# A two-layer transformer stack with two mixtures of experts: norm, router and experts in one block, running counts by one scan, and plain gathers in the self attention

**Profile.** How to read it: one execution, slowest core, us unless ns; L and a number is a source line. 1 busy time by engine, 2 the same in 40 slices (tenths; PEclk the granted TensorE clock), 3 DMA queues, 4 the chain that set the end, 5 groups by cost and what they waited for, 6 DMA issues and landing times. The chain is left out here.

```text
span 2051.0 us, 38220 instructions
## 1 busy us (share of the span) xinstructions
PE 1777.1 (87%) x13228; PEld 1107.1 (54%) x13228; DVE 972.4 (47%) x1896; ACT 650.5 (32%) x1181; POOL 519.4 (25%) x623
## 2 busy tenths in 40 slices
PE   5984848999999925899958999987978999999987
PEld 5872421222222213788846777763434457888876
DVE  5566967888888535122213545544664311111111
ACT  3561322766677711322211111111221102222211
POOL 1001344244444401222223332210010212333332
PEclk9996976999999966899988999997999999999999
DMA  3004879588776258343333221203315117485662
GB/s 126 21 31 169 283 232 164 106 130 126 128 125 97 35 143 284 104 163 126 115 82 55 46 41 36 41 17 128 123 55 167 41 51 206 112 255 138 163 135 36
DMA packets 139040, 237.70 MB, mean 116 GB/s; under 512 B 24224, under 2 KB 70488, under 8 KB 137808
## 3 DMA queue, kind: packets, MB, share of 16 engines
q1 hardware_dynamic: 91696, 149.16, 28.9%
q0 software_dynamic: 26336, 61.85, 13.5%
q10 hardware_dynamic: 20928, 25.70, 3.6%
HBM read 166.17 MB, written 69.83 MB: 115 GB/s over the span
## 5 line engine op out<-in xcount | busy, mean ns | idle before, releaser
L1880 PEld LDWEIGHTS moe_gu_ps<-moe_xsT,moe_wgu 128*128 128x128 f32 (+1 forms) x3104 | 358.7, 187 | 44.0 <-issue 42.9
L1880 PE MATMUL moe_gu_ps<-moe_xsT,moe_wgu 128*128 128x128 f32 (+1 forms) x3104 | 361.8, 276 | 4.9 <-issue 4.2
L957 DVE TENSOR_REDUCE xatt_neg_max<-xatt_s_ps 128x1 f32<-128x512 f32 x512 | 318.6, 684 | 83.5 <-PE xatt_s_ps L883 83.2
L1025 ACT ACTIVATE xatt_probs<-xatt_s_ps 128x1024 f32<-128x1024 f32 x256 | 251.0, 1020 | 107.6 <-PE xatt_s_ps L900 87.8
L883 PE MATMUL xatt_s_ps<-xatt_k,xatt_q 102*128 102x512 bf16 x512 | 186.7, 406 | 44.2 <-DMA xatt_v<-v_aug 29.3
L2076 DVE TENSOR_TENSOR moe_act_t<-moe_gate,moe_gu_ps 128x128 f32<-128x128 f32 (+1 forms) x194 | 55.5, 287 | 276.1 <-ACT moe_gate L1940 276.1
L1888 PE MATMUL moe_y_ps<-moe_wd,moe_act_t 128*128 128x512 f32 (+1 forms) x388 | 181.5, 599 | 5.5 <-DVE moe_act_t L2076 5.5
L1940 ACT ACTIVATE moe_gate<-moe_gu_ps 128x128 f32<-128x128 f32 (+1 forms) x194 | 53.6, 276 | 387.9 <-PE moe_gu_ps L1880 387.9
L900 PE MATMUL xatt_s_ps<-xatt_q,xatt_k 105*128 105x512 bf16 x512 | 153.6, 383 | 1.7 <-issue 0.9
L883 PEld LDWEIGHTS xatt_s_ps<-xatt_k,xatt_q 102*128 102x128 bf16 x512 | 41.3, 98 | 206.8 <-DVE xatt_neg_max L957 114.6
L2081 DVE TENSOR_SCALAR moe_y<-moe_y_ps,moe_slot_weight 128x512 f32 x77 | 57.8, 751 | 185.0 <-PE moe_y_ps L1888 164.9
(11 more groups left out here) (255 smaller groups left out, 2475.0 us busy)
## 6 DMA issues: line engine op xcount, KB each, us to landing
moe_wd<-in_moe_w_down SPq DMA_DIRECT2D x24, 512.0 KB, 7.5
moe_wgu<-in_moe_w_gate SPq DMA_DIRECT2D x16, 704.0 KB, 4.7
moe_wgu<-in_moe_w_up SPq DMA_DIRECT2D x16, 704.0 KB, 6.4
y_rows<-moe_y POOLq DMA_DIRECT2D x38, 256.0 KB
v_aug<-xproj_v_out POOLq DMA_DIRECT2D x8, 1024.0 KB, 5.9
xatt_v<-v_aug SPq DMA_DIRECT2D x32, 256.0 KB
moe_xn<-moe_ln_xn ACTq DMA_DIRECT2D x8, 1024.0 KB, 4.4
k_parts<-xproj_part ACTq DMA_DIRECT2D x16, 384.0 KB, 6.7
```

The lines of the kernel that those rows point to most:

```text
L957: nc.vector.tensor_reduce(neg_max[g % 2][:, j:j + 1], s1_ps[:, bank], AX.X, ALU.max, negate=True).then_inc(max_done, 1)
L1025: nc.scalar.activation(probs[:, u % 4], s2_ps[:, u % 2], ACT.Exp).then_inc(exp_done, 1)
L1880: mm = nc.tensor.matmul(gu_ps[0:size, m, g * P:(g + 1) * P], wgu[s][:, g, c, at:at + size], xsT[:, c], start=(c == 0), stop=(c == DC - 1))
```

**Old kernel.**

- time, median of 3: 2058.14 us (2057.36 to 2058.99)
- the profiled execution: 2052.64 us, its span 2051.0 us
- busy: PE / DVE / ACT / POOL: 1777.1 / 972.4 / 650.5 / 519.4 us

**Computes.**

```python
N, D = 2048, 512
x = x + rg_lru(ln(x))                                   # sublayer 1
x = x + cross_attention(ln(x), ctx, mask)               # 2: softmax(q k) v, 8 batches
def moe(x, router, gate, up, down, bias, E):            # top 2 of E experts
    scores = x @ router
    probs = softmax(scores)
    idx = top_k(scores + bias, 2)                       # layer 0: no bias
    w = probs[idx] / sum(probs[idx])
    return sum_k w[k] * (silu(x @ gate[idx_k]) * (x @ up[idx_k])) @ down[idx_k]
x = x + moe(ln(x), ..., E=8)                            # 3: F = 256
x = x + causal_self_attention(ln(x))                    # 4: over 8 positions, 16 heads
x = x + channel_attention(ln(x), ctx, ctx)              # 5
x = x + moe(ln(x), ..., bias, E=16) + swiglu(ln(x), shared_weights)   # 6: F = 352
```

**Modification.** Five parts:

- Cross attention: the four DMAs that spread the denominators are issued by SyncE, between its loads, no longer by ScalarE.
- Mixtures: the norm, the transposes and the router share one block with the experts. The rows of x are loaded two tiles at a time, router scores of one lot of four tiles stand between the transposes of the next, and the fold follows per lot. Weight loads no longer wait for the norm's end.
- Routing: scores are read in PSUM; the softmax is not divided by its sum (the two weights are divided by theirs in any case); the weights are worked out after the counts; the 16 additions that count tokens tile by tile become one scan over a layout by expert; products for both choices are one instruction each.
- Mixture 0 stores as many result tiles as there are, not an even number.
- Self attention: both rows of a token are gathered plainly into buffers, and VectorE adds them to x (two additions a tile); the gathers run four tiles ahead at the most.

```diff
 # cross attention
+                def spread_sums(b, s):
+                    sp.wait_ge(out_read, 1 + GROUPS * (b + 1))
+                    for h in range(GROUP):
+                        row = ROW_TILE * h + HD
+                        sp.dma_start(den[ROW_TILE * h:ROW_TILE * (h + 1)],
+                                     total[s][row:row + 1].rearrange("p g (j c) -> p (g j) c", c=GROUPS * D // ROW_TILE)).then_inc(sums_loaded, 16)
...
                             load(b + ahead_b, ahead_g, (GROUPS * s + g + LOADED) % SLOTS)
                         if first:
                             continue
+                        if g == 0:
+                            spread_sums(b - 1, 1 - s)
                         if g == 1:
                             spread_inverses(b - 1)
...
-                    if g == GROUPS - 1:
-                        act.wait_ge(out_read, 1 + GROUPS * (b + 1))
-                        act.wait_ge(inv_stored, 16 * b)
-                        act.sem_inc(act_seen, 1)
-                        for h in range(GROUP):
-                            row = ROW_TILE * h + HD
-                            act.dma_start(den[ROW_TILE * h:ROW_TILE * (h + 1)],
-                                          total[s][row:row + 1].rearrange("p g (j c) -> p (g j) c", c=GROUPS * D // ROW_TILE)).then_inc(sums_loaded, 16)
 # self attention
-                    dve.wait_ge(x_ready, n + 1)
+                    for c in range(TOP):
+                        dve.wait_ge(gathered[c][s], 8 * (n - s + 2))
+                        if c > 0:
+                            dve.wait_ge(x_summed, TOP * n + c)
+                        nc.vector.tensor_tensor(tile(n), tile(n), result[c][s][:], ALU.add).then_inc(x_summed, 1)
+                    dve.wait_ge(x_summed, TOP * (n + 1))
+                    dve.sem_inc(sums_seen, 1)
                     nc.vector.bn_stats(stats[:], tile(n)).then_inc(stats_done, 1)
...
-                def gather(n, c):
-                    if n >= STEPS:
-                        return
-                    if c > 0:
-                        pool.wait_ge(gathered[c - 1][n % 2], 16 * (n // 2 + 1))
+                def gather(n):
+                    if n > 1:
+                        pool.wait_ge(x_summed, TOP * (n - 1))
                         pool.sem_inc(gather_seen, 1)
-                    pool.indirect_dma_start(x[:, n * D:(n + 1) * D], None, y_rows[:, :],
-                                            bass.IndirectOffsetOnAxis(ap=pos[:, c, n:n + 1], axis=0),
-                                            compute_op=ALU.add).then_inc(gathered[c][n % 2], 16)
+                    for c in range(TOP):
+                        pool.indirect_dma_start(result[c][n % 2][:], None, y_rows[:, :],
+                                                bass.IndirectOffsetOnAxis(ap=pos[:, c, n:n + 1], axis=0)).then_inc(gathered[c][n % 2], 16)
...
                 for n in range(STEPS):
-                    gather(n + 3, 1)
-                    gather(n + 4, 0)
                     if n + FIRST < STEPS:
-                        tile_ready(n + FIRST)
+                        power(n + FIRST, n % 2)
+                    if n + 4 < STEPS:
+                        gather(n + 4)
                     pool.wait_ge(xn_done, n + 1)
                     pool.sem_inc(xn_seen, 1)
                     nc.gpsimd.tensor_tensor(tile(n), tile(n), bd[:], ALU.add).then_inc(based, 1)
 # mixtures, SyncE
-        normalized_transpose(nc, name + "_ln", ...)
+                if x_in is not None:
+                    sp.dma_start(x_tiles[:, 0:2], x_rows[:, 0:2]).then_inc(x_in_tiles[0], 16)
+                sp.dma_start(ident[:], IDENT).then_inc(router_loaded, 16)
+                if x_in is not None:
+                    for i in range(1, NT // 2):
+                        sp.dma_start(x_tiles[:, 2 * i:2 * i + 2], x_rows[:, 2 * i:2 * i + 2]).then_inc(x_in_tiles[i], 16)
+                sp.dma_start(fold[:], FOLD).then_inc(router_loaded, 16)
+                sp.wait_ge(rw_zeroed, 1)
+                sp.dma_start(rw[:, :, 0:E], router_w.rearrange("(c p) e -> p c e", p=P)).then_inc(router_loaded, 16)
...
 # mixtures, TensorE
-                pe.wait_ge(loaded, 16 * LOADS)
+                pe.wait_ge(router_loaded, 16 * 3)
+                for i in range(LOTS):
+                    for j in range(LOT):
+                        transpose_xn(i, j)
+                        if i > 0 and j == 1:
+                            scores(i - 1)
+                    if i > 0:
+                        folded(i - 1)
+                scores(BLOCKS - 1)
+                folded(BLOCKS - 1).then_inc(logit_full, 1)
...
 # mixtures, VectorE
+                statistics(0)
+                for i in range(LOTS):
+                    if i + 1 < LOTS:
+                        statistics(i + 1)
+                    normalize(i)
                 dve.wait_ge(loaded, 16 * LOADS)
+                link(nc.vector.tensor_tensor(tri[:], tri[:], ones[:], ALU.subtract))
                 dve.wait_ge(logit_full, 1)
-                link(nc.vector.tensor_copy(logit[:], r_ps[:, 0:NT * E].rearrange("p (t e) -> p t e", t=NT)))
-                link(nc.vector.tensor_reduce(most[:], logit[:], AX.X, ALU.max))
-                nc.vector.tensor_tensor(key[:], logit[:], by_token(most[:]), ALU.subtract).then_inc(shift_done, 1)
-                dve.wait_ge(exp_done, 1)
-                link(nc.vector.tensor_reduce(most[:], prob[:], AX.X, ALU.add))
-                link(nc.vector.reciprocal(most[:], most[:]))
-                link(nc.vector.tensor_tensor(prob[:], prob[:], by_token(most[:]), ALU.mult))
...
-                    link(nc.vector.tensor_tensor(pick[:], prob[:], chosen[k][:], ALU.mult))
-                    link(nc.vector.tensor_reduce(weight[k][:], pick[:], AX.X, ALU.add))
...
-                link(nc.vector.memset(before[:, 0], 0.0))
-                for t in range(1, NT):
-                    link(nc.vector.tensor_tensor(before[:, t], before[:, t - 1], both[:, t - 1], ALU.add))
-                nc.vector.tensor_tensor(count[:], before[:, NT - 1], both[:, NT - 1], ALU.add).then_inc(both_done, 1)
+                flat = [ap[:].rearrange("p e t -> p (e t)") for ap in (before, carry, both)]
+                nc.vector.tensor_tensor_scan(*flat, 0.0, ALU.mult, ALU.add).then_inc(both_done, 1)
...
 # mixture 0, GpSimd, the last stores
+                if by_slot is not None:
+                    with pool.Fori(CERTAIN, tiles_in_all) as n:
+                        scatter(n, n & 1, None)
+                    pool.wait_ge(scattered, 16 * tiles_in_all)
+                    pool.sem_inc(seen_pool, 1)
+                    return
```

More of the change, by code:

```diff
@@ L1175, in self_attend @@
         FIRST = 2
-        x_ready = st.sem("x_ready")
+        x_summed = st.sem("x_summed")
+        sums_seen = st.sem("sums_seen")
+        result = [[st.sb(f"result{c}_{s}", [P, D]) for s in range(2)] for c in range(TOP)]
         gathered = [[st.sem(f"gathered{c}_{s}") for s in range(FIRST)] for c in range(TOP)]
@@ L1793, in _ @@
                     load_expert(e)
+                if by_slot is not None:
+                    for i in range((A - CERTAIN + 1) // 2):
+                        sp.wait_ge(x_in_tiles[i], 16)
+                    sp.sem_inc(seen_sp, 1)
+                    sp.dma_start(by_slot[0][CERTAIN * P:A * P].rearrange("(a p) d -> p a d", p=P),
+                                 x[:, 0:(A - CERTAIN) * D].rearrange("p (a d) -> p a d", d=D)).then_inc(rows_stored, 16)
                 sp.wait_ge(bounds_done, 1)
@@ L1805, in _, with transpose_xn, scores @@
                 pe.sem_inc(y_done, 1)
-                pe.wait_ge(loaded, 16 * LOADS)
-                for b in range(BLOCKS):
+                def transpose_xn(i, j):
+                    n = LOT * i + j
+                    pe.wait_ge(xn_done, n + 1)
+                    if n > 1:
+                        pe.wait_ge(xnT_read, n - 1)
+                    for c in range(DC):
+                        mm = nc.tensor.transpose(y_ps[:, j % 2, c * P:(c + 1) * P], xn[i % 2][:, j, c * P:(c + 1) * P],
+                                                 ident[:])
+                    mm.then_inc(xnT_full, 1)
+                def scores(b):
+                    pe.wait_ge(xnT_read, LOT * (b + 1))
                     if b > 1:
@@ L1815, in _, with folded @@
                     mm.then_inc(lt_full, 1)
[L1816 to L1821, removed]
+                def folded(b):
+                    pe.wait_ge(lt_done, b + 1)
+                    for t in range(JT * b, JT * (b + 1)):
+                        mm = nc.tensor.matmul(r_ps[:, t * E:(t + 1) * E], logits_t[:, t * P:(t + 1) * P], fold[:],
+                                              start=True, stop=True)
+                    return mm
+                pe.wait_ge(router_loaded, 16 * 3)
[8 more added lines that the diff above has]
+                folded(BLOCKS - 1).then_inc(logit_full, 1)
                 def shared_up(b, m):
@@ L1856, in _ @@
```

(25 more changed lines are left out.)

154 lines of the change are left out of this document (95 added, 59 removed).

**Predicted.** TensorE was taken to bound cross attention, self attention and both expert loops, the norm and small VectorE instructions the stretches ahead of the loops. Terms −14 − 18 − 8 − 6 + 6 = −40 took 2058 to 2018 us, range 2003 to 2036.

**After the run.** Faster: a run takes 1.1% less time than it did.

| | before | after |
|---|---|---|
| time, median | 2057.75 us (2056.93 to 2058.99, 4 runs) | 2036.05 us (2033.62 to 2038.56, 4 runs) |
| the profiled execution | 2052.64 us, span 2051.0 us | 2034.35 us, span 2032.7 us |
| busy: PE / DVE / ACT / POOL | 1777.1 / 972.4 / 650.5 / 519.4 us | 1774.1 / 974.9 / 650.8 / 501.3 us |

The ratio is 0.9894, with a 95% interval of 0.9877 to 0.9911: the changed kernel is 21.7 us, about 1.1%, faster. The spans of the two profiled executions differ by 18.3 us. The direction is as forecast; the forecast of 40 us was almost twice what came, and 2036.05 us is the very end of the forecast range of 2003 to 2036.

What follows compares the result with a forecast made beforehand.

Steps and rivals of the forecast that it cites:

- Cross attention, −14 us: Cross attention: moving ScalarE's four DMA issues gives back at most 2.5 us, counted as 2 us, seven times: −14.
- The routing chain of mixture 0, −7 us: Mixture 0, scores to one-hots, 17.7 us: some 20 of about 50 links go, 15 count additions among them; −7.
- Ahead of the scores −7 us: Mixture 0 before the router scores: scores between the transposes and the missing meeting of engines give −7 us.
- −1 us by a smaller first load: Mixture 0, ahead of the scores: the smaller first load gives −1 us.
- The store that is left out, −3 us: End of mixture 0: dropping the extra store gives −3 us.
- Mixture 1, −8 us up to the start of the shared expert: Mixture 1: shorter routing is hidden behind full TensorE; only the shared expert's start, waiting for the exponential, moves: −8 us.
- −6 us for the first tile: Self attention: first tile waits 13.51 us for two serial accumulating gathers; plain ones bring it 6 us sooner.
- +6 us for the steps: Self attention steps: two additions before every norm, less a faster last norm instruction, net about +0.4 us, 14 times: +6.
- The rival: Self attention: additions and slowed gathers hold TensorE 3 us a step, 48 us over 16 steps, about 2066 us; slower: 0.03.

**Why the size of the gain was missed and the direction was right.**

The kernel became faster by 21.7 us mainly because ScalarE no longer issues the four DMAs that spread each batch's denominators. With only those issues put back on ScalarE the kernel took 2047.58 us, 11.5 us more than the 2036.05 us of the change; they hold ScalarE for 2.44 us in each of seven batches, and TensorE then waited up to 1.7 us for a small copy that ScalarE makes behind them, 11.0 us in all. Without them that wait is gone. The forecast gained about 40 us, and the 2036.05 us reached are the very end of its range of 2003 to 2036. What was missing is mostly one step: the 8 us expected in the head of mixture 0 (from its first load of x to the reading of the router scores) became a loss of about 2 us, as stores of normed rows, slowed by the weight loads that now run beside them, hold up the norm.

Step by step, as the prediction had it:

- **Cross attention, −14 us, from one group of 14.12 us among groups of 11.65: 2 us, seven times.** Right in the mechanism and nearly in the size. The sublayer's last update of x came 12.5 us earlier, of which 0.9 us arose ahead of its first group's output. A batch gained 1.6 us and not 2, since the group behind the long one had been a short one, 11.12 us instead of 11.96.
- **The routing chain of mixture 0, −7 us, by about 20 of 50 links less.** Right: from scores to one-hots 17.7 us became 10.9, with 35 instructions of VectorE instead of 64. The count of tokens, 15 dependent additions before, is one scan of 0.42 us.
- **Ahead of the scores −7 us, by interleaving and by the meeting of engines that is gone, and −1 us by a smaller first load.** This is the step that failed. The smaller first load did bring its 1 us (first statistics 3.8 us after the first issue, 4.8 before). But from the first load to the reading of the scores the mixture took 42.1 us instead of 40.1, where 32 had been forecast. The prediction asked what the change removes and not what the removed order had kept apart. In the old order the weights were loaded only after the norm, from 31.4 us after the first load of x on; in the new one SyncE goes on to them while rows are still normed and stored, from 12.0 us on. The DMA share rose from 0.79 and 0.60 to 1.03 and 1.06 (402 GB/s), the store of 1 MB of normed rows took 9.9 us to land instead of 4.4 (medians over both mixtures), and the norm, which has two buffers, waited 6.97 + 3.03 us for the third and the fourth lot. Two experiments show that this is the cause, each from its side. With four buffers and nothing else changed the head took 36.7 us and the kernel 2030.16 us (2028.98 to 2030.69). With two buffers and the weight loads held back the store let go of its buffer after 4.3 us instead of 10.8, and the head took 37.2 us.
- **This part of the forecast would have been too high without the waits, too.** Even with four buffers the head gained 3.4 us over the kernel before, not 8. One piece is that the router's weights come late, behind all of x: loaded ahead of it, they gave 1.7 us. The other is that scores between the transposes give nothing: with all scores behind all transposes the head of mixture 0 was 1.1 us shorter, that of mixture 1 1.2 us longer. What four buffers leave of the gain (4.5 us with the scores behind the transposes) comes from the shared block and the smaller first load. The combination of early router weights and four buffers was not run, so it stays open whether 32 us can be reached.
- **The store that is left out, −3 us.** Right: from the last result on VectorE to the self attention's first gather 15.5 us became 12.4, with one store fewer behind that result.
- **Mixture 1, −8 us up to the start of the shared expert.** Less than half: 3.7 us (from 37.2 to 33.5 us after the first statistics), and 2.7 to 3.4 us by the four other traces with the same code there. The norm waits 2.91 + 2.28 us for its stores in the same way. Holding the weights back took those waits away, and the scores came 3.6 us sooner, but then the shared expert waited 5.34 us for its own weights and began no sooner. Here the early loads cost at one place what they give at the other.
- **The shared expert from its start on.** Not in the prediction: its first 32 matmuls took 16.76 us instead of 15.45, at a granted clock of 0.82 instead of 0.90 of full speed in their first 15.6 us (means of stretches at the two levels, 1.2 and 2.4 GHz). So 1.3 us of the earlier start were lost again. Behind that the mixture lost 1.8 us more, which was not taken apart. In all six kernels that put scores between transposes, mixture 1 took 497.5 to 498.0 us from the start of the shared expert to the end; with all scores behind the transposes it took 495.7, against 494.5 before the change. So most of this loss goes with the interleaved order; by what way stays open.
- **Self attention, −6 us for the first tile, +6 us for the steps (0.4 us in each of 14).** The direction of both was right; the first was too large, and the second came out at its number partly by luck. The first tile's statistics began 9.2 us after the first gather instead of 12.9, a gain of 3.7: the second row of the tile still arrived 2.1 us after the first had been added. The 15 intervals between the additions to x took 280.3 us instead of 274.1. The two additions come before every norm, and TensorE waited for the norm's output 14 times, 12.1 us in all. But an ordinary step grew by only 0.25 us (18.67 instead of 18.42), 2.7 us over eleven of them. Two late steps grew by 1.2 us each: there GpSimd has no gather left to issue, its own addition runs beside the norm again, and the norm's last instruction takes 1.49 us and not 0.55. The last interval grew by 1.15 us (17.5 instead of 16.4), and that is not of this part: in the other five kernels with plain gathers it took 15.4 to 16.7 us. From the first gather to the 15th addition the plain gathers took 308.3 to 309.7 us in six traces, the accumulating ones 307.8 and 307.9 in two. So this part of the change costs about 1.5 us; the difference of the times with the accumulating gathers put back, 1.6 us, is inside their scatter.
- **The rival, 3 us a step in the self attention and 2066 us.** It did not come about; an ordinary step grew by 0.25 us, the two worst by 1.2 us.

In sum: 12.5 + 0.9 − 1.9 + 6.8 + 3.0 + 3.7 − 6.2 − 1.1 + 3.7 − 3.1 = 18.3 us, the difference of the two spans. The forecast's terms were 14 + 8 + 7 + 3 + 8 + 6 − 6 = 40. The largest gap is that of mixture 0's head, 10 of the 22 us between the sums; mixture 1's start adds 4, what followed it 3, the first tile of the self attention 2, and smaller losses the rest.

On the slow stores the Trainium skill, in "DMA: Bandwidth & Descriptors", section "Issuing engines are not separate DMA queues", says that DMAs started by different engines run on the same 16 DMA engines and interleave, so that issuing from several engines saves issue time only. Both halves agree with this case: the stores issued by ScalarE slowed from 4.4 to 9.9 us beside loads issued by SyncE, and moving the denominators' issues to SyncE saved ScalarE their 2.44 us of issue time.

On the norm's instruction, the Trainium skill, in "GPSIMD Engine Reference", section "Specifications", says that GpSimd shares its SBUF interfaces with VectorE, which contend when VectorE's instruction is in a mode with two ports or has two inputs in SBUF. The traces do not show the mode, but the contention: the same instruction takes 1.50 us beside GpSimd's addition to the tile (1.26 us long) and 0.55 us where that addition starts only after it.

**What to carry to other kernels.**

When a change lets a bulk load start earlier, look in the window where it will now run for small transfers that something waits for, above all stores that free a double buffer: read the DMA share there, and price the store by what it takes when that share reaches 1, not by what it took before. One more buffer, or a wait of the loading engine, then gives back the loss; which of the two is better depends on how soon the loaded data is needed. An engine whose next small result the critical engine needs at once should issue no DMAs. The price can be read before anything is built, but from the critical engine's own waits (11.0 us here) or from the length of a whole batch, and not from the one round that holds the issue: 2.5 us longer there, 0.8 us shorter in the next.

Before a difference between two traces is put down to a change, look at the same stretch in every other trace that has the same instructions in it. Here the self attention differed by 2.3 us between the two traces compared, and by up to 2.2 us among six traces with the same instructions in it.

**What the runs showed of the hardware.**

- A store of 1 MB that let go of its buffer 4.3 us after its issue at a DMA share of 0.59 (208 GB/s) took 10.8 to 12.4 us at a share of 1.03 to 1.06 (371 to 402 GB/s). The total throughput rose 1.8 to 1.9 times, the store took 2.5 to 2.9 times as long: it got a smaller part of a larger sum.
- A load of the router's weights, issued at 742.34 behind eight loads of x, let TensorE start only at 751.66, 9.3 us later.
- A scan over 128 elements on each of 128 partitions takes 0.42 us on VectorE, 0.13 us more than an elementwise instruction of the same size (0.29 us). It replaces 15 dependent additions.
- The same 32 matmuls at the start of the shared expert took 1.3 us more in the changed kernel, at a granted clock of 0.82 instead of 0.90. Ahead of them TensorE had waited for 1.19 us and had done scores and folds with waits between them. With all scores and folds in one stretch of 8.5 us ahead of the same wait, they took 15.71 us at 0.89. What set the clock is not shown: with the weight loads held back they took 15.46 us at 0.90 after a wait of 5.34 us, with the interleaved order.
- An indirect gather held GpSimd for 1.54 to 1.67 us when it added to its target and for 0.95 to 1.26 us when it did not.
